# The residual's diagonal added in PSUM by identity matmuls, and the map's high part made by ScalarE

### What is the reference?

```python
phi, g = phi_w @ x1 + phi_b, g_w @ x1 + g_b      # x1 normalised, 256 channels x 1024 positions
mat    = g @ phi.T / N                           # 128 x 128
u      = (bn_scale * w_w) @ mat                  # 256 x 128
A      = u @ theta_w + diag(1 / rstd_of_norm)    # the map; the diagonal carries the residual
out    = A @ x1 + bias
```

### What was edited?

VectorE's two sums and its high part go. ScalarE scales the identity by the diagonal (`dg`) once the second norm is known, and TensorE adds it to the map's bank with two fp32 matmuls ahead of the map's own. ScalarE copies the bank to fp16 (`ah`), and VectorE subtracts that from the bank (`al`). A result's matmuls wait for `ah` and, for the first result of an image, for `al` as well before they begin. The wide identity `ident2` and its set-up on GpSimd and VectorE go.

```diff
+            def residual_diagonal(l, i):
+                act.wait_ge(*vec_gn2(l, "diag"))
+                for ct in range(CT):
+                    nc.scalar.activation(dg[:, i, ct, :], ident, ACT.Copy,
+                                         scale=diag[:, i, ct:ct + 1]).then_inc(act_map.sem, 1)
+
+            def map_hi(l, i):
+                act.wait_ge(*pe_l1(l, "a"))
+                if exists(l - PAIR):
+                    act.wait_ge(*pe_out(l - PAIR, "fin3"))
+                nc.scalar.activation(ah[:, i, :, :], a_ps, ACT.Copy).then_inc(act_map.sem, 1)
...
-            def map_sum(l, i):
-                dve.wait_ge(*pe_l1(l, "a"))
-                dve.wait_ge(*vec_gn2(l, "mres"))
-                for ct in range(CT):
-                    nc.vector.scalar_tensor_tensor(af[:, ct, :], ident2[:, ct, :], diag[:, i, ct:ct + 1], a_ps[:, ct, :],
-                                                   ALU.mult, ALU.add).then_inc(vec_l1.sem, 1)
-            def map_parts(l, i):
-                dve.wait_ge(*vec_l1(l, "af1"))
-                nc.vector.tensor_copy(ah[:, i, :, :], af[:, :, :]).then_inc(vec_l1.sem, 1)
-                dve.wait_ge(*vec_l1(l, "ah"))
-                nc.vector.tensor_tensor(al[:, i, :, :], af[:, :, :], ah[:, i, :, :], ALU.subtract).then_inc(vec_l1.sem, 1)
+            def map_lo(l, i):
+                dve.wait_ge(*act_map(l, "ah"))
+                nc.vector.tensor_tensor(al[:, i, :, :], a_ps, ah[:, i, :, :], ALU.subtract).then_inc(vec_l1.sem, 1)
...
-            def apply_theta(l, free):
+            def apply_theta(l, i, free):
                 if free:
                     pe.wait_ge(*free)
...
+                pe.wait_ge(*act_map(l, "dg1"))
+                for ct in range(CT):
+                    nc.tensor.matmul(a_ps[:, ct, ct * P:(ct + 1) * P], ident, dg[:, i, ct, :], start=ct == 0, stop=False,
+                                     skip_group_check=True)
                 pe.wait_ge(*vec_l1(l, "uh"))
-                for n, (out, terms) in enumerate(chunks):
-                    without_lo(RHS, out, terms, start=n == 0)
+                for out, terms in chunks:
+                    without_lo(RHS, out, terms, start=False)
...
             def result(l, i, j, free, bank=6):
...
-                pe.wait_ge(*vec_l1(l, "ah"))
+                pe.wait_ge(*act_map(l, "ah"))
+                if j == 0:
+                    pe.wait_ge(*vec_l1(l, "al"))
                 without_lo(LHS, ps[:, bank, :], terms)
-                pe.wait_ge(*vec_l1(l, "al"))
                 with_lo(LHS, ps[:, bank, :], terms).then_inc(pe_out.sem, 1)
```

More of the change, by code:

```diff
@@ L122, in build @@
         ident16 = sb("ident16", [P, P], F16)
-        ident2 = sb("ident2", [P, CT, C])
+        dg = sb("dg", [P, PAIR, CT, P])
         ones16 = sb("ones16", [P, P], F16)
@@ L192, in build @@
         bias = sb("bias", [P, PAIR, CT])
-        af = tmp_w
         ah, al = (sb(f"a_{i}", [P, PAIR, CT, C], F16) for i in "hl")
@@ L264, in build @@
         vec_l1 = steps("vec_l1", ["pl0", "pl1", "pl2", "pl3", "mth", "mtl", "uh", "ul",
-                                  "af0", "af1", "ah", "al", "biasa", "bias"])
+                                  "al", "biasa", "bias"])
+        act_map = steps("act_map", ["dg0", "dg1", "ah"])
         pe_l1 = steps("pe_l1", ["pg0", "pg1", "pg2", "pg3", "mat", "uu", "a", "ba"])
@@ L272, in build @@
         w2_loaded = ctx.enter_context(nc.semaphore("w2_loaded"))
-        pool_w = steps("pool_w", ["ones16", "sixteens", "quarters", "ones32", "minus_half", "tiny", "ident2"])
+        pool_w = steps("pool_w", ["ones16", "sixteens", "quarters", "ones32", "minus_half", "tiny"])
         act_w = steps("act_w", ["rsqrt", "csqrt"])
@@ L281, in build @@
             "ident16", "w1th", "w1tl", "b1s",
-            "ident2a", "ident2b", "rrec", "crec", "rf0", "rf1", "cf0", "cf1", "bm0", "beta0", "bm1", "wbs", "wbb", "const1",
+            "rrec", "crec", "rf0", "rf1", "cf0", "cf1", "bm0", "beta0", "bm1", "wbs", "wbb", "const1",
             "w2s0", "w2s1", "w2h", "w2l", "wpgh", "wpgl",
@@ L373, in _ @@
             nc.gpsimd.memset(tiny[:, :], TINY).then_inc(pool_w.sem, 1)
-            nc.gpsimd.memset(ident2[:, :, :], 0.0).then_inc(pool_w.sem, 1)
             pool.wait_ge(*pool_w(0, "minus_half"))
@@ L543, in slot @@
                     x1_hi(p, 1, 1)
+                    residual_diagonal(p, 1)
                     finish(a - 2, 0, t - 2, 0)
@@ L632, in slot @@
                         nc.scalar.activation(zt[:, i, :], ps[:, 4 + i, :].bitcast(F16), ACT.Copy).then_inc(act_em.sem, 1)
+                if lp:
+                    map_hi(p, 1)
                 if cv:
@@ L636, in slot @@
                         x1_hi(a, 0, ct)
+                    residual_diagonal(a, 0)
                 if em:
@@ L673, in slot @@
                     norm_x1(b, 1, 0)
+                    map_hi(a, 0)
             slots(act, slot)
@@ L739, in batch_norm_roots @@
             def batch_norm_roots():
-                dve.wait_ge(*pool_w(0, "ident2"))
-                nc.vector.tensor_copy(ident2[:, 0, 0:P], ident).then_inc(vec_w.sem, 1)
-                nc.vector.tensor_copy(ident2[:, 1, P:C], ident).then_inc(vec_w.sem, 1)
                 dve.wait_ge(*act_w(0, "rsqrt"))
@@ L1042, in add_mean @@
                 dve.wait_ge(*vec_l1(l, "biasa"))
+                dve.wait_ge(*vec_gn2(l, "mres"))
                 if exists(l - PAIR):
@@ L1064, in slot @@
                 if lp:
-                    map_parts(a - 2, 0)
                     map_bias(a - 2, 0)
@@ L1186, in slot @@
                 if lp:
-                    map_sum(p, 1)
-                    map_parts(p, 1)
+                    map_lo(p, 1)
                 if cv:
@@ L1229, in slot @@
                 if cv:
-                    map_sum(a, 0)
+                    map_lo(a, 0)
             slots(dve, slot)
@@ L1528, in slot @@
                 if lq and em:
-                    result(q, 1, 3, vec_l1(q + 1, "af1"))
+                    result(q, 1, 3, vec_l1(q + 1, "al"))
                 if lq and not em:
@@ L1622, in slot @@
                 if lp:
-                    apply_theta(p, vec_gn2(a, "grp") if cv else act_out(p - 1, "out3"))
+                    apply_theta(p, 1, vec_gn2(a, "grp") if cv else act_out(p - 1, "out3"))
                 if em:
@@ L1674, in slot @@
                 if cv:
-                    apply_theta(a, vec_gn2(b, "grp"))
+                    apply_theta(a, 0, vec_gn2(b, "grp"))
             slots(pe, slot)
```

### Where does the old version spend its time?

One profiled execution on the slowest core, in us unless ns is written; L12 is line 12 of the kernel. 1 busy time (PEld: TensorE's weight loads), 2 busy tenths in 40 slices (PEclk: granted clock), 3 DMA queues, 4 the chain that ended last, 5 costly groups with the idle time before them and its releaser, 6 DMA issues. The chain is left out here.

```text
span 745.2 us, 20333 instructions
## 1 busy us (share of the span) xinstructions
PE 589.2 (79%) x7946; PEld 410.9 (55%) x7946; DVE 593.9 (80%) x1521; ACT 412.0 (55%) x644; POOL 159.3 (21%) x99
## 2 busy tenths in 40 slices
PE   0465567878888989796889679896798989889886
PEld 0454455455666756563666547564566747555443
DVE  5667668989899888996899588995889898975652
ACT  4426436664676568563776347672676543554442
POOL 1400400340125020511134020430215120302220
PEclk9985568799999999998999879998999999999999
DMA  5400400240034002420054000720031201321022
GB/s 235 170 2 2 170 1 2 63 166 1 2 116 170 31 2 80 178 87 3 2 153 161 32 2 2 255 87 4 2 111 40 80 2 48 104 106 52 6 86 86
DMA packets 13702, 54.02 MB, mean 72 GB/s; under 512 B 1056, under 2 KB 1056, under 8 KB 13472
## 3 DMA queue, kind: packets, MB, share of 16 engines
q1 hardware_dynamic: 13600, 52.61, 19.7%
HBM read 35.83 MB, written 16.78 MB: 71 GB/s over the span
## 5 line engine op out<-in xcount | busy, mean ns | idle before, releaser
L386 POOL TENSOR_TENSOR x_l<-x,x_h 128x1024 f16<-128x1024 f32 x32 | 69.3, 2167 | 107.1 <-ACT x_h L526 106.0
L404 POOL TENSOR_TENSOR x_l<-xs,x_h 128x1024 f16<-128x1024 f32 (+1 forms) x32 | 69.6, 2189 | 88.6 <-ACT x_h L513 88.6
L1007 DVE SCALAR_TENSOR_TENSOR pg_l<-ps,pg_h 128x512 f16<-128x512 f32 x64 | 43.8, 685 | 31.4 <-ACT pg_h L466 30.4
L518 ACT ACTIVATE x<-x,gshift,gscale 128x1024 f32<-128x1024 f32 x32 | 39.5, 1235 | 42.8 <-DVE gshift L859 42.8
L466 ACT ACTIVATE pg_h<-ps 128x512 f16<-128x512 f32 x64 | 38.0, 594 | 45.0 <-PE ps L1247 43.9
L1241 PE MATMUL ps<-wpg_h,x_h 128*128 128x256 f16 x256 | 60.7, 277 | 0.0
L1241 PE MATMUL ps<-wpg_l,x_h 128*128 128x256 f16 x256 | 60.1, 275 | 0.0
L1310 PE MATMUL ps<-zz,xt_l 128*128 128x32 f16 x768 | 24.9, 181 | 38.8 <-ACT zz L442 22.0
L1241 PE MATMUL ps<-x_h,a_h 128*128 128x512 f16 x128 | 49.8, 389 | 6.5 <-DVE a_h L1030 5.9
L422 ACT ACTIVATE rec_h<-ps 128x512 f16<-128x512 f32 x64 | 35.6, 592 | 33.0 <-PE ps L1400 33.0
L476 ACT ACTIVATE ob<-ps,bias 128x512 f32<-128x512 f32 x32 | 21.9, 685 | 56.7 <-PE ps L1247 44.8
(11 more groups left out here) (231 smaller groups left out, 1750.7 us busy)
## 6 DMA issues: line engine op xcount, KB each, us to landing
image<-x_dram SPq DMA_DIRECT2D x16, 1024.0 KB, 6.9
xres<-x_dram SPq DMA_DIRECT2D x16, 1024.0 KB, 5.5
out_dram<-pack SPq DMA_DIRECT2D x16, 512.0 KB, 5.9
out_dram<-ob SPq DMA_DIRECT2D x16, 512.0 KB, 3.1
pack<-pack_dram SPq DMA_DIRECT2D x1, 1280.0 KB, 11.6
pack<-pack_dram SPq DMA_DIRECT2D x1, 939.0 KB, 4.8
```

The lines of the kernel that those rows point to most:

```text
L386: nc.gpsimd.tensor_tensor(x1l[:, i, ct, :], x1[:, i, ct, :], x1h[:, i, ct, :], ALU.subtract).then_inc(pool_gn2.sem, 1)
L404: nc.gpsimd.tensor_tensor(xl[:, k, 0:n], xs[:, k, 0:n], xh[:, k, 0:n], ALU.subtract).then_inc(pool_gn1.sem, 1)
L518: nc.scalar.activation(x1[:, i, ct, :], x1[:, i, ct, :], ACT.Identity, bias=gshift2[:, ct:ct + 1], scale=gscale2[:, ct:ct + 1]).then_inc(a ...
L1007: nc.vector.scalar_tensor_tensor(pl[:, 2 * j:2 * j + 2, :].rearrange("p t c -> p (t c)"), ps[:, 4 + j % 2, :], S_PHI / (S_XN * S_W), ph[:, ...
```

### What were the times without the change?

| | |
|---|---|
| Median of 3 runs | 748.37 us |
| Span of the profiled execution | 745.2 us |
| TensorE matmul busy | 589.2 us (79%) |
| VectorE busy | 593.9 us (80%) |
| ScalarE busy | 412.0 us (55%) |
| GpSimd busy | 159.3 us (21%) |
| TensorE's weight loads waiting for `a_h` (VectorE) | 8.1 us, 6 times, longest 3.3 us |
| ScalarE waiting for the second norm's `gshift` (VectorE) | 42.8 us, 16 times |

### Faster or slower?

Change in run time: +1.0%.

The changed kernel took 755.01 us (median of 4 runs, 752.72 to 756.14), the kernel before on the same chip 747.63 us. The ratio is 1.0105, 95% interval 1.0075 to 1.0134. The profiled execution had a span of 754.3 us, against 745.2 us.

A forecast was written before the change was run, and what follows sets the result against it. Hand-overs between TensorE and VectorE, both about 80% busy, were taken as the bound. About 4 us over seven slots and about 1.8 us near the end, less some 1 us, made about -5 us: 743.5 us, range 738.5 to 749.

The forecast's parts named there:

- What VectorE is relieved of: Per map: VectorE's 1.98 us of sums, high and low part shrinks to about 0.6 us; 22 us over 16 maps.
- The step that failed: ScalarE's added 0.59 us read and about 0.55 us of copies hide in its 3.10 us idle at a slot's first map.
- The fp32 matmuls: TensorE, two per map: 0.45 us per map, 7 us in all; exposed only for the image at a slot's end.
- The gain in the middle: Seven slots: some 1.0 us per slot less 0.4 us of matmuls, about 4 us; TensorE waits take back half the saving.
- The gain near the end: High part of 1.59 us kept TensorE waiting 2.78 us; with ScalarE making it, the result starts about 1.8 us earlier.
- The rival named: Fp32 matmuls and longer wait lie on TensorE's path each slot, VectorE's saving turns idle: 752 us; slower given 0.12.
- the longer wait of TensorE: Near the end, the first result now waits for the low part as well: some 1 us lost.

### Why was the prediction wrong?

The prediction was 743.5 us, and the kernel took 755.01 us, 1% more than before and not 0.6% less. The main cause is a wait that the change makes at the end of each slot: VectorE stands still for 1.79 us until ScalarE has made the map's high part. Taking it away made the kernel 4.1 and 4.3 us faster in two pairs of runs. Beside it stand the place of TensorE's code at the loop's jump, and, smaller, the fp32 matmuls.

- **What VectorE is relieved of: about right.** 1.4 us per map, 22 us, was forecast. Its instructions on the map fell from 34.7 to 11.0 us, 23.7 us, and its busy time as a whole from 593.9 to 566.5 us, 27.4 us.
- **The step that failed: only the map in the middle of a slot was followed through ScalarE's order.** The prediction said that ScalarE's new read hides in its idle time, and took that from the middle map. For the map at the slot's end it counted the saved work and the fp32 matmuls, and took ScalarE's high part as free. There ScalarE first runs a 1.24 us normalisation, which waits for VectorE. VectorE then waits 1.79 us for the high part before it may go on to the next slot's mass. From the norm's shift to that mass it takes 2.56 us where it took 0.9 to 1.0 us: 4.9 us over the three slot ends without a jump. With the two ScalarE instructions swapped and nothing else, the kernel took 4.1 us less in one pair (756.34 to 752.21 us) and 4.3 us less in another (763.13 to 758.84 us); both pairs had TensorE's code moved to another place by idle waits in its program. At the code's original place the same swap took the wait from 1.79 to 0.33 us in the profile, but its time, 753.27 us at a ratio of 1.0122, was not distinguishable from the changed kernel's at 1.0105. Why the 4 us don't show there stays open: in its profile the tail was 2.5 us longer.
- **What was not thought of: the place of the code.** At each of three jumps back of the loop TensorE idled 5.1 to 5.5 us before, and 6.8 to 6.9 us after, with no semaphore to wait for: 4.4 us more in all. Code comes in 16 KB pieces. In the changed kernel one more piece is fetched per turn of the loop, 0.3 to 0.5 us before the other at the jump, and the two took 1.6 to 2.2 us and not 1.0. The kernel before, with 44 idle waits put at its start and nothing of the change, took 4.2 us more (749.60 us, ratio 1.0058, 1.0035 to 1.0081), with two pieces fetched together in the one jump gap of its profile that grew to 4.40 us. With 28 such waits it took 746.08 us, no more than before. The Trainium skill, page "Runtime: NRT & Kernel Launch", section "Instruction fetch mechanics", says that code is refilled in blocks of 16 KiB, that prefetch is purely sequential, and that a taken branch outside the present blocks stalls until the target block is fetched. The trace agrees in the size, 16,384 bytes per packet, and in a first gap of 2.9 us or more at every jump of the two kernels compared; that the extra piece is the next in sequence, past the loop, fits the second point and is not shown.
- **The fp32 matmuls: near in size.** 0.45 us per map was estimated, and 0.54 us stood exposed at the slot's end. At the ends without a jump the longer wait for ScalarE hides them; at the three jumps they add 1.4 us, by what those ends grew beyond TensorE's gaps (5.8 against 4.4 us), and 0.55 us ahead of the last map.
- **The gain in the middle: smaller than counted.** About 1.0 us per slot was expected, before the fp32 matmuls; the seven slot bodies got 0.7 us shorter in all. In the slot at 490 us VectorE reached its next EM step 2.2 us earlier after the slot's start, then idled 0.64 and 0.71 us for TensorE and 0.47 us for ScalarE, which now also scales the identity (0.68 us in the same place), and at the slot's last norm 0.4 us was left.
- **The gain near the end: right in mechanism, given back.** TensorE's 2.78 us wait for the high part vanished, where 1.8 us was forecast. But the stretch from one norm to the next took 24.37 us after and 24.32 us before, so it bought nothing.
- **The rival named.** It put the other side at 752 us by the matmuls and the longer wait of TensorE. The side was right and the reason was at most a part of it. With the high part made early, the code moved by 185 idle waits, and both of those costs still there, the kernel took 2.8 us more than the kernel before with the same waits; the gaps at the jumps explain 0.8 to 2.6 us of that, by which of them count, and 0.2 to 2 us are left for those costs, net of what the change saves. No run had the change without them.

How much of the measured 7.4 us each cause takes isn't settled. The wait is worth 4.1 to 4.3 us by two pairs, and nothing that could be measured by the one run at the code's original place. The code's place is worth 4.4 us in one profile, and moving the code of the kernel before cost 4.2 us. The fp32 matmuls come to about 2 us. That is more than the loss, and the start and the slot bodies, 2.5 and 0.7 us shorter in the profile, give back a part.

### What carries over to other kernels?

When work moves to an engine with idle time, look at the instruction that stands before it in that engine's order at every place where it runs, and ask who waits behind it: an idle engine can be idle because it waits for the very engine that one wants to relieve. In a kernel with a hardware loop, compare the gaps at the jumps before a change of one per cent is put down to what it computes. A copy of the old kernel with a few idle waits at its start prices the code's place, if the waits are truly hidden.

### What did the runs show of the hardware that was not expected?

- A jump back of TensorE's program cost 3.6 to 7.1 us of idle time, with loop bodies of nearly the same length. It changed when idle waits ahead of the loop moved the code, and it came in two gaps: 3.18 and 0.49 us at one jump of the kernel before with 185 idle waits, 4.31 and 2.48 us in the changed kernel.
- Whether two pieces are fetched together at a jump is not set by TensorE's code alone. With identical TensorE code it happened at three of three jumps in one profile and at one of three when two ScalarE instructions had changed places.
- Satisfied waits are not free on TensorE: 200 of these instructions (two waits in each) put the first matmul at 22.72 us, and 110 at 12.87 us, though up to 8.4 us of it was idle; 28 and 44 delayed it by less than 0.3 us. From 110 to 200 that is 0.11 us each ((22.72 - 12.87) / 90).
